# Mixer loop of a Mamba-2 block: another order of the work within a pair of heads

### What does this kernel compute?

```python
z, xBC, dt = split(layernorm(x) @ in_proj_w.T)        # z and x: 4096 wide, B and C: 128 each, dt: 64
x, B, C = split(silu(causal_conv1d(xBC, conv_w, conv_b)))   # 4 taps
dt = softplus(dt + dt_bias)
Adt = dt * -exp(A_log);  Acs = cumsum(Adt)            # within a chunk, for each of 64 heads
L  = exp(segsum(Adt))                                 # lower triangle of decays
Yd = einsum('bcln,bcsn,bhcls,bcshp->bclhp', C, B, L, x * dt)
states = einsum('bcln,bhcl,bclhp->bchpn', B, exp(Acs[-1] - Acs), x * dt)
prev   = scan(state * exp(Acs[-1]) + states)          # from chunk to chunk
Yo = einsum('bcln,bchpn,bhcl->bclhp', C, prev, exp(Acs))
y  = rmsnorm((Yd + Yo + x * D) * silu(z)) * norm_w    # then y @ out_proj_w.T
```

### What does the change do?

On TensorE, the transposes of the first half of x move behind the second projection, the first two spreads stand between the two sets of transposes, and the fourth spread and the state products move from behind the third projection into its middle. On ScalarE, the four relu pieces of a pair (`decay` 0 to 3) move ahead: two stand right behind the second eviction, ahead of the first tap, and two ahead of the third eviction; the gate's square is a step of its own between the third and the fourth piece, its scaled copy moves behind the eviction of `z2`, and the second tap, the first silu of x and the two exp pieces move too. On VectorE, the gate's multiplication is a function of its own; that of the second half moves behind the two scalings of the transposed x, and `state_steps` stands ahead of `M`. One wait of the first silu of x is now on the semaphore of the outputs' sum (`s_Ye`) and no longer on the gate's (`s_g`). Shapes, counts of instructions and buffers stay as they are.

```diff
--- before.py
+++ after.py
@@ -553,26 +553,27 @@
                         outputs(i - 2, 1)
                     if i == 1:
                         table_transposes()
-                    if j < 32:
-                        x_transposes(j, 0)
                     if i < 32:
                         proj(f"x{i}", 1)
                     if j < 32:
-                        x_transposes(j, 1)
+                        x_transposes(j, 0)
                         spread(j, 0)
                         spread(j, 1)
-                    if i < 32:
-                        proj(f"x{i}", 2, lambda: spread(j, 2))
+                        x_transposes(j, 1)
+
+                    def middle():
+                        spread(j, 2)
                         spread(j, 3)
                         states(j)
+
+                    if i < 32:
+                        proj(f"x{i}", 2, middle)
                         proj(f"x{i}", 3, lambda: spread(j, 4))
                         spread(j, 5)
                         proj(f"z{i}", 2)
                         proj(f"z{i}", 3)
                     elif i == 32:
-                        spread(j, 2)
-                        spread(j, 3)
-                        states(j)
+                        middle()
                         spread(j, 4)
                         spread(j, 5)
                 tensor.wait_ge(s_ac, 33)
@@ -643,7 +644,7 @@
                     scalar.wait_ge(s_cv, taps[(k, hf)] + 1)
                     j = int(k[1:]) if k[0] == "x" else 0
                     if j >= 2 and hf == 0:
-                        scalar.wait_ge(s_g, 2 * (j - 1))
+                        scalar.wait_ge(s_Ye, 2 * (j - 1))
                         scalar.wait_ge(s_t1, j - 1)
                     scalar.activation(conv_out(k, hf), acc_half(k, hf), AF.Silu).then_inc(s_sl, 1)
 
@@ -680,10 +681,12 @@
                         scalar.wait_ge(s_Y, 2 * j)
                     scalar.activation(stb[:, :, :], ST[:, :, :], AF.Copy).then_inc(s_stb, 1)
 
-                def gate_out(j):
+                def gate_square(j):
                     scalar.wait_ge(s_g, 2 * j + 2)
                     scalar.wait_ge(s_ac, j + 1)
                     scalar.activation(g2[:, :], gf[:, :], AF.Square).then_inc(s_sq, 1)
+
+                def gate_out(j):
                     if j >= 2:
                         scalar.wait_ge(d_gw[j % 2], 16 * (j // 2))
                     scalar.activation(gw[j % 2][:, :], gf[:, :], AF.Copy,
@@ -738,34 +741,39 @@
                     j = i - 1
                     if i < 32:
                         evict(f"x{i}", 0)
-                    if i >= 2:
-                        gate_out(i - 2)
-                    if i < 32:
                         evict(f"x{i}", 1)
-                        tap(f"x{i}", 0)
                     if j < 32:
                         decay(j, 0)
                         decay(j, 1)
                     if i < 32:
+                        tap(f"x{i}", 0)
+                    if j < 32:
+                        decay(j, 2)
+                    if i >= 2:
+                        gate_square(i - 2)
+                    if j < 32:
+                        decay(j, 3)
+                    if i < 32:
                         evict(f"x{i}", 2)
                     if j < 32:
-                        decay(j, 2)
-                        decay(j, 3)
                         decay_exp(j)
+                        decay(j, 4)
                     if i < 32:
                         evict(f"x{i}", 3)
                     if j < 32:
-                        decay(j, 4)
                         decay(j, 5)
                     if i < 32:
-                        conv_silu(f"x{i}", 0)
+                        tap(f"x{i}", 1)
                     if j < 32:
                         state_cast(j)
                     if i < 32:
-                        tap(f"x{i}", 1)
                         evict(f"z{i}", 2)
+                    if i >= 2:
+                        gate_out(i - 2)
+                    if i < 32:
+                        conv_silu(f"x{i}", 0)
+                        evict(f"z{i}", 3)
                         conv_silu(f"x{i}", 1)
-                        evict(f"z{i}", 3)
                 scalar.wait_ge(s_rv, 1)
                 scalar.activation(rq[:, :], rv[:, :], AF.Sqrt).then_inc(s_rs, 1)
             B.scalar(act)
@@ -845,11 +853,15 @@
                         pYd[:, :], op0=ALU.mult, op1=ALU.add).then_inc(s_Ye, 1)
                     vector.wait_ge(s_v.h, a)
                     vector.wait_ge(s_Ye, 2 * j + hf + 1)
-                    step(vector.tensor_add(t2[hf][:, :], t2[hf][:, :], tE[hf][:, :]))
+                    return s_v.up(vector.tensor_add(t2[hf][:, :], t2[hf][:, :], tE[hf][:, :]))
+
+                def gate(j, hf, m):
+                    vector.wait_ge(s_v.h, m)
                     if hf == 0 and j >= 1:
                         vector.wait_ge(s_gw, j)
                     vector.wait_ge(s_qe, NQ[(f"z{j}", 2 + hf)] + 1)
-                    vector.tensor_mul(gf[:, sl], t2[hf][:, :], sz[j % 2][:, sl]).then_inc(s_g, 1)
+                    vector.tensor_mul(gf[:, 512 * hf:512 * hf + 512], t2[hf][:, :],
+                                      sz[j % 2][:, 512 * hf:512 * hf + 512]).then_inc(s_g, 1)
 
                 vector.memset(raw[0][:, 0:3], 0.0)
                 vector.memset(raw[1][:, 0:3], 0.0)
@@ -909,8 +921,8 @@
                 for i in range(1, 34):
                     j = i - 1
                     if i >= 2:
-                        y_steps(i - 2, 0)
-                        y_steps(i - 2, 1)
+                        gate(i - 2, 0, y_steps(i - 2, 0))
+                        m = y_steps(i - 2, 1)
                     if j < 32:
                         vector.wait_ge(s_t0, j + 1)
                         if j >= 1:
@@ -918,17 +930,20 @@
                         scaled(xddp, pT[0], ddT[:, 0:8, :], j).then_inc(s_e0, 1)
                         vector.wait_ge(s_t1, j + 1)
                         scaled(xdd, pT[1], ddT[:, 8:16, :], j).then_inc(s_e1, 1)
+                    if i >= 2:
+                        gate(i - 2, 1, m)
+                    if j < 32:
                         if j >= 1:
                             vector.wait_ge(s_Y, 2 * j)
                         scaled(xdt, pT[1], dtT, j).then_inc(s_e1, 1)
                     if i < 32:
                         conv(f"x{i}", 0)
                     if j < 32:
+                        state_steps(j)
                         vector.wait_ge(s_E, j + 1)
                         vector.tensor_mul(M[:, :, :], M[:, :, :],
                                           _bc(CBT[:, :, :].rearrange("p c t -> p (c t)"), 1, 2)
                                           ).then_inc(s_M, 1)
-                        state_steps(j)
                     if i < 32:
                         conv(f"x{i}", 1)
                 vector.wait_ge(s_rp, 1)
```

### What did one profiled run look like?

One profiled execution on the slowest core, in us unless ns is written; L12 is line 12 of the kernel. 1 busy time (PEld: TensorE's weight loads), 2 busy tenths in 40 slices (PEclk: granted clock), 3 DMA queues, 4 the chain that ended last, 5 costly groups with the idle time before them and its releaser, 6 DMA issues.

```text
span 2949.8 us, 35964 instructions; the slowest of 8 cores (2812.7 to 2949.8 us)
## 1 busy us (share of the span) xinstructions
PE 2220.8 (75%) x11962; PEld 1037.2 (35%) x11962; DVE 1065.6 (36%) x1995; ACT 975.5 (33%) x1612; POOL 898.6 (30%) x933
## 2 busy tenths in 40 slices
PE   3778888888888884899589775766657665777776
PEld 1334434344343442344334332332323232333332
DVE  4576666767667664123253111111111111111111
ACT  3656576666666664000201111111111111111111
POOL 0111121211212111010022554545445453555552
PEclk9889999999999996899789887987878787888888
DMA  7799978788787877678676989396979797856827
GB/s 196 146 121 133 128 108 115 109 113 116 108 115 108 116 99 153 119 124 193 236 157 136 227 189 212 58 240 110 227 117 218 142 221 134 178 135 125 157 46 176
DMA packets 167746, 432.24 MB, mean 147 GB/s; under 512 B 69056, under 2 KB 85824, under 8 KB 152576
## 3 DMA queue, kind: packets, MB, share of 16 engines
q0 software_dynamic: 145280, 363.65, 71.6%
q1 hardware_dynamic: 22288, 66.30, 7.3%
HBM read 1016.36 MB, written 156.31 MB: 398 GB/s over the span
## 4 chain that ended last, share of the span: by engine, by line
PE 28%; another core or an unknown queue 12%; DMA 12%; issue 3%; DVE 3%; POOL 2%; ACT 0%; DVEq 0%; ACTq 0%; POOLq 0%; SPq 0%
PE pgu L1358 12%; PE pm L1051 7%; PE pd L1421 7%; DMA PG<-wex,g_rt 5%; DMA PD<-wex,idx 4%; DMA PG<-wc,g_wrb 2%; DMA xl_scr<-xn 1%; POOL PD L1276 1%; PE ptf L1383 1%; PE ph L1369 1%; DVE hm L1512 1%; DMA ynb<-yn_scr 1%; DVE hTm L1519 0%; POOL PG L1265 0%
## 5 line engine op out<-in xcount | busy, mean ns | idle before, releaser
L429 PE MATMUL pq<-xln,wt 128*128 128x512 bf16 x3184 | 732.9, 382 | 18.4 <-ACT sz L622 16.3
L1421 PE MATMUL pd<-PD,hTm 128*128 128x512 bf16 x1320 | 396.8, 460 | 259.2 <-DVE hTm L1519 104.2
L1358 PE MATMUL pgu<-PG,xTm 128*128 128x512 bf16 x2256 | 549.4, 393 | 39.8 <-DMA PG<-wex,g_rt 36.9
L429 PEld LDWEIGHTS pq<-xln,wt 128*128 128x128 bf16 x3184 | 302.7, 99 | 378.4 <-issue 53.4
L1519 DVE COPY hTm<-ph 128x256 bf16<-128x256 bf16 x165 | 48.0, 291 | 833.4 <-PE ph L1369 405.8
L1358 PEld LDWEIGHTS pgu<-PG,xTm 128*128 128x128 bf16 x2256 | 220.5, 101 | 288.3 <-issue 85.1
L381 POOL TENSOR_TENSOR accq<-accq,g 128x1024 f32<-128x1024 f32 x32 | 75.1, 2346 | 808.2 <-ACT g L686 808.2
L1276 POOL DMA_INDIRECT PD<-wex,idx x282 | 281.1, 997 | 85.9 <-issue 79.2
L1421 PEld LDWEIGHTS pd<-PD,hTm 128*128 128x128 bf16 x1320 | 140.7, 112 | 457.3 <-issue 374.5
L808 DVE SCALAR_TENSOR_TENSOR acc<-raw,cw,acc 128x1024 f32<-128x1024 bf16 x192 | 246.5, 1284 | 122.3 <-ACT acc L638 108.5
L1478 ACT ACTIVATE xTm<-ptf 128x512 bf16<-128x512 bf16 x188 | 112.0, 596 | 351.4 <-remote 174.5
(11 more groups left out here) (220 smaller groups left out, 2464.2 us busy)
## 6 DMA issues: line engine op xcount, KB each, us to landing
wc<-wex POOLq DMA_DIRECT2D x128, 512.0 KB, 22.9
wt<-w1p POOLq DMA_DIRECT2D x66, 512.0 KB, 19.8
xf<-xin SPq DMA_DIRECT2D x16, 1024.0 KB, 5.6
wc<-wsx POOLq DMA_DIRECT2D x18, 512.0 KB, 48.9
yn_scr<-gw SPq DMA_DIRECT2D x32, 256.0 KB, 2.3
ynb<-yn_scr SPq DMA_DIRECT2D x4, 2048.0 KB, 23.1
g_xln2f<-w2t POOLq DMA_DIRECT2D x8, 1024.0 KB, 25.9
xres<-xin SPq DMA_DIRECT2D x32, 256.0 KB, 5.5
```

The source lines that it names most:

```text
L429: mm = tensor.matmul(pq[q % 2][0:m, 0:b - a], w[:, kc, 0:m], xln[:, kc, a:b], start=(kc == 0), stop=(kc == KC - 1))
L1358: mm = tensor.matmul(pgu[(3 * i + j) % 2][:, :], src[:, kc, :], PG[P][:, j, 512 * kc:512 * kc + 512], start=(kc == 0), stop=(kc == KC - 1))
L1421: mm = tensor.matmul(pd[db // 2][:, (db % 2) * 512:(db % 2) * 512 + 512], hT[i % 2][:, kc, :], PD[P][:, kc, db * 512:db * 512 + 512], star ...
```

### How fast was the old version?

| | before |
|---|---|
| time, median of 3 runs (lowest, highest) | 2974.02 us (2958.74, 2983.83) |
| the profiled execution: time | 2952.46 us |
| its span on the slowest core (core 4) | 2949.8 us |
| spans of the 8 cores | 2812.7 to 2949.8 us |
| mean granted TensorE clock of the 8 cores | 0.896 to 0.908 |
| PE busy in the whole span, core 4 | 2220.8 us (75%) |
| DVE, ACT, POOL busy | 1065.6, 975.5, 898.6 us |
| the loop over pairs of heads | roughly 100 to 1150 us of the span |

### Did it help?

Faster: a run takes 3.8% less time than it did.

| | before | changed |
|---|---|---|
| time, median (lowest, highest) | 2978.93 us of 4 runs (2958.74, 3071.26) | 2862.27 us of 4 runs (2852.79, 3078.86) |
| ratio to before, 95% interval | | 0.962 (0.954 to 0.970) |
| the profiled execution: time | 2952.46 us | 2855.37 us |
| its span on the slowest core (core 4) | 2949.8 us | 2853.1 us |
| loop, first to last eviction of z, core 4 | 160.0 to 1130.7: 970.7 us | 162.3 to 1000.1: 837.8 us |

The change makes the kernel 3.8% faster. The highest run of either kernel is one in which a die ran at a lower clock; the ratio leaves such runs out. The profiled spans differ by 96.7 us on core 4: the loop is 132.9 us shorter and starts 2.3 us later, the stretch up to the output projection is 15.2 us longer, and all behind it 18.7 us longer.

The account below looks back on a forecast made before the run. The prediction took TensorE to set the mixer loop's pace, with DMA close to a limit; waits of 4.36 us a pair, 135 us over 31 pairs, cut to four fifths, 108 us, gave 2866 us, range 2830 to 2925.

Parts of the forecast that it names:

- The forecast's sum of these waits: Mixer loop, TensorE: three waits gone in full give 4.36 us a pair, 135 us over 31 pairs.
- the relu wait: Before TensorE's third spread, for the first relu pieces: 60.8 us over 24 pairs, 2.5 us a pair, forecast to go.
- the tap behind the relus: On ScalarE: the 1.24 us tap no longer stands ahead of the relus.
- the earlier spreads: On TensorE: spreads come one set of transposes, 0.6 us, earlier against the third projection.
- the transposes that TensorE does meanwhile: On TensorE: one set of transposes, 0.6 us, is work to do while the relus run.
- VectorE's wait: Before the second half of the outputs, TensorE waits for VectorE: 30.9 us, 1.3 us a pair, forecast to go.
- The wait for the eviction of z: TensorE's wait of 13.0 us, 0.5 us a pair, forecast to go as that eviction gets ahead of a silu.
- The fifth taken off for DMA: Mixer loop: four fifths of 135 us taken, 108 us, since DMA comes close to a limit.
- The forecast's figure for it: DMA share in the loop: 0.80 at 30 us a pair would become 0.92 at 26 us, more early on.
- the layers behind the loop start earlier and keep their length: Behind the mixer loop: layers should start earlier with unchanged length.
- The way to the other side: Mixer loop: late weights, or delayed square holding fourth relu, exp and outputs over 4.3 us; 2990 us; slower chance 0.03.

### Why was the prediction right?

**The main cause is that TensorE's waits for other engines within a pair of heads are gone.** TensorE sets the pace of the loop, and it had idled some 4.4 us in each pair: for the first relu pieces of the decays (60.8 us from 400 to 1120 us of the profile; TensorE's third spread of the decays writes the tile that the first piece reads), for VectorE before the outputs (30.9 us), for the eviction of z (13.0 us). In the changed kernel the first two are zero and the last is 2.4 us over 600 us. The loop over 31 pairs went from 970.7 to 837.8 us, 31.3 to 27.0 us a pair. The forecast's sum of these waits was 4.36 us a pair, 135 us; the loop got 132.9 us shorter. In steady state a pair took 30.7 us and not 30 (2249 weight loads of the projection in 720 us, 96 to a pair), so the waits were 4.5 us of each; that is a small error of counting. With DMA relieved the loop was 154.6 us shorter than before on core 0 (971.5 to 816.9 us), so smaller idle times than these three went as well. The forecast was 2866 us and the kernel took 2862.27 us, and that nearness is partly luck: the loop gave 132.9 us where 108 were forecast, and the stretches behind it, which were to keep their length, took back 33.9 us of it in the profiled runs.

**Which moves did it.** The forecast named three for the relu wait: the tap behind the relus, the earlier spreads, and the transposes that TensorE does meanwhile. The first holds: moved alone in the kernel before, the relus took 64.0 of 136.0 us off the loop on core 0, and the wait before the third spread fell from 2.5 to 1.15 us, by about the tap's 1.24. The other two are the step that failed: with TensorE's order put back to the old one and the rest left changed, TensorE waited for no relu, the loop took 832.9 us against 835.5 and the kernel 0.956 of the time before (0.951 to 0.960), so TensorE's new order adds nothing; where TensorE never idles a pair takes 25.70 us with it and 25.56 us without. What the forecast did not name for this wait is the gate on ScalarE. The trace before has it: ScalarE idled 3.9 us before the square, did 2.2 us of square and copy, and ended the second eviction (`raw<-pq`) only 2.6 us after the projection, whose 16 matmuls ran from 641.40 to 645.02 us:

```profile
645.02 1.06 ACT L686 ACTIVATE g<-gf 128x1024 f32<-128x1024 f32 x1 [3.92 <-DVE gf L852]
...
645.98 1.13 ACT L689 ACTIVATE gw<-gf,nrm_s 128x1024 bf16<-128x1024 f32 x1
...
647.02 0.58 ACT L628 ACTIVATE raw<-pq 128x512 bf16<-128x512 f32 x1
```

With the gate steps alone put back into the changed kernel, the spreads waited 1.2 us a pair and the loop was 26.0 us longer; with the relus alone put back, 0.85 us and 24.3 us (two profiles of one kernel, on two chips, differed by 8 us). The time of the kernel, 0.9645 and 0.9648 of before against 0.962, doesn't tell either from the whole change. Neither costs as much as the relus alone gained: each leaves the relus early enough that most of the wait stays away, and only both together make the whole of it. So the shares can't be added up.

**VectorE's wait**, 1.3 us a pair before the outputs, went as forecast. The reason given was that its last convolution waited 2.4 us for ScalarE's second tap. With only the relus moved that wait stayed (2.5 us for each tap) and so did TensorE's 1.35 us; with either the gate, the relus or TensorE's order put back alone it was zero. Among what all three keep are the earlier second tap and the scan ahead of the decays' product; which of them it is was not tried.

**The wait for the eviction of z** was to go because that eviction moves ahead of a silu. It fell from 16.7 to 2.7 us over the loop of core 0 with the relus moved and nothing else, so most of it needed no move of its own.

**The fifth taken off for DMA**, 27 of the 135 us, was right in kind, and is shown. With faster pairs DMA ran at a share of 1.01 to 1.02 from 200 us to the end of the loop, against 0.79 to 0.84 from 400 us on before, and weights landed after 36.8 us instead of 19.8. When three quarters of each weight load were left out, TensorE was busy 100 of 100 us instead of 95 or 96, the loop took 816.9 instead of 835.5 us and the stretch up to the output projection 53.6 instead of 72.1 us. So DMA holds back up to 37 us at that point. The forecast's figure for it was too small: it scaled the share of 0.80 by the lengths of a pair, 30 and 26 us, to 0.92. The share does not follow the bytes: it was 0.59 at 106 GB/s with the weights cut and 0.83 at 114 GB/s before. By bytes, an estimate from these rows, 112 GB/s over 30.7 us are 3.4 MB a pair, which take 26.7 us at the 129 GB/s seen at a full share, more than the 25.7 us that TensorE needs; from 539 to 698 us the changed kernel took 26.6 us a pair. Half of the 37 us falls where the forecast didn't look: behind the loop, where the weights and activations of the output projection queue behind what the loop issued. The activations (`ynb`) landed after 23.1 us before and after 37.4 us in the changed kernel on core 4:

```profile
ynb<-yn_scr SPq DMA_DIRECT2D x4, 2048.0 KB, 23.1
...
ynb<-yn_scr SPq DMA_DIRECT2D x4, 2048.0 KB, 37.4
```

On core 0 the first four loads of the projection's weights took 37.6 us before, 52.6 us changed and 35.0 us with three quarters of the loop's weights left out. That the layers behind the loop start earlier and keep their length missed by that: the stretch grew from 55.0 to 70.2 us on core 4. The rest behind it was 18.7 us longer on core 4 and 12.3 us shorter on core 0 in the profiled runs; one kernel's two profiles differed there by 23 us (1757.1 and 1780.4 us from the first matmul of the output projection to the end, TensorE's order put back), so this isn't laid to the change.

**The way to the other side**, late weights or a square that holds back the fourth relu piece by more than was gained, did not come about: the square stands before the fourth relu piece, but that piece still ended at 665.7 us, 3 us before TensorE needed it at 668.76 us, and late weights cost tens of microseconds and not the whole gain.

### What carries over to other kernels?

Where one engine sets the pace and its idle time has few releasers, the waits summed over the loop give a sound estimate of what reordering can bring; but follow each releaser back on its own engine, since what stood in front of the relus was first the gate, then the tap, and with either put back alone four fifths of the loop's gain remained. Before counting such a gain, divide the bytes of one iteration by the rate at a full DMA share and don't scale the share: here that gives 26.7 us a pair, and a queue filled in the loop is paid for behind it. Undo each part of a reordering by itself; here TensorE's part could have been left alone.

### What did the runs show of the hardware?

A vector instruction got longer with its neighbour's timing. GpSimd's addition of squares (128x1024 f32) took 2.35 us before, when it ran beside VectorE's scalings out of PSUM; in the changed order it falls on VectorE's convolution and takes 3.19 us, and the three convolution steps take 5.96 us instead of 4.06 (mean 1599 instead of 1284 ns). The groups of the kernel before, whose means in the changed kernel are 1599 and 3181 ns:

```profile
L808 DVE SCALAR_TENSOR_TENSOR acc<-raw,cw,acc 128x1024 f32<-128x1024 bf16 x141 | 181.1, 1284 | 86.1 <-ACT acc L638 75.9 <-DVE acc L808 0.5
...
L381 POOL TENSOR_TENSOR accq<-accq,g 128x1024 f32<-128x1024 f32 x24 | 56.3, 2347 | 605.6 <-ACT g L686 605.6
```

With the gate steps put back both are at 2.35 us and 1284 ns again. The Trainium skill, GPSIMD Engine Reference, section Specifications, says that the SBUF interfaces are "Shared with VectorE (contention with DVE instructions in a 2-port perf mode or with two SBUF inputs)"; the convolution step has two SBUF inputs, and the trace agrees. It costs nothing here, as TensorE was busy 100 of 100 us with both at their longer times when DMA was relieved.

With TensorE busy 100 of 100 us, its granted clock stayed at 1.00, the level of 2.4 GHz; it had shown 0.98 to 1.00 when busy 85 of 100.
